# Second half of the query fusion behind step 0, other banks for the first Strassen pair, and three moved instructions

## What was changed

Only the first half of the query fusion, the bias of its four channel blocks and the transposes of token groups 0 to 3 now stand before unit 0. The second half, its bias and the transposes of groups 4 to 7 stand between the values and the layer-0 row of unit 0. The loads and the lists of ScalarE, VectorE and GpSimd follow that order. The first Strassen step takes banks 6, 1 and 7, and P2 comes before P3 in the first step of each group. `s2` goes one tile later, the weight sums of the second group one z step later, and at step 16 of each group GpSimd waits for the last `sum_t4`.

```diff
-            if t + 1 < NT and c == (3 if t else 4):
+            if t + 1 < NT and c == 4:
                 yield "s2", t + 1, 0
@@ pe_order
-            yield "P3", i
-            yield "P2", i
+            if i == i0:
+                yield "P2", i
+                yield "P3", i
+            else:
+                yield "P3", i
+                yield "P2", i
@@ bank_uses
+        elif i == 0:
+            use((what, i), {0: 6, 1: 1, 2: 7}[BANK_OF[what]])
@@ pe_prog
+        fuse("k", 0)
+        fuse("k", 1)
+        e.wait_ge(d_b16, 16)
+        fused_bias("k", ("bias", "k"), 0, 8)
+        fuse("q", 0)
+        fused_bias("q", ("bias", "q", 0), 0, 4)
+        for g in range(4):
             transpose_x(g)
...
+            if u == 0:
+                fuse("q", 1)
+                fused_bias("q", ("bias", "q", 1), 4, 8)
+                for g in range(4, 8):
+                    transpose_x(g)
+                for g in range(4, 8):
+                    emptied(e, ("xt", g))
             layer0(0, u)
@@ act_prog
         fuse_evac("k", 1)
-        fuse_evac("q", 0)
         ln_rstd(0, 0, 4)
-        e.wait_ge(r_nb, 1)
-        for g in range(4):
-            e.activation(xntm[g][:], xt[g][:], AF.Identity, scale=rstd[:, g:g + 1],
-                         bias=tcol("nb", g)).then_inc(r_xna, 1)
-        fuse_evac("q", 1, (0, 4, 5, 6, 7, 2))
-        ln_rstd(1, 4, 8)
-        for g in range(0, 8, 2):
-            xt_evac(g)
+        fuse_evac("q", 0, (0, 4, 5, 6, 7, 2))
+        xt_evac(0)
+        xt_evac(2)
...
         tanh_kq(0)
+        v_evac(0)
         whole_turns(0)
-        v_evac(0)
+        sin_cos(0)
+        ln_rstd(1, 4, 8)
+        fuse_evac("q", 1)
+        xt_evac(4)
+        xt_evac(6)
@@ VectorE's list
-        bias_add("k")
-        fuse_evac("q", 0)
-        for g in range(5):
+        bias_add("k", ("bias", "k"), 0, 8)
+        for g in range(4):
             ln_stats(g)
...
+        for g in range(4):
             ln_norm(g)
-        bias_add("q")
+        bias_add("q", ("bias", "q", 0), 0, 4)
...
+        xt_evac(1)
+        xt_evac(3)
+        fuse_evac("q", 0, (1, 3))
...
+        turns(0)
+        for g in range(4, 8):
+            ln_stats(g)
+        for g in range(4, 8):
+            ln_norm(g)
+        memory(0)
         diff0(0)
-        turns(0)
+        retrieve(0)
         diff0(1)
         diff0(2)
+        fuse_evac("q", 1)
+        bias_add("q", ("bias", "q", 1), 4, 8)
+        xt_evac(5)
+        xt_evac(7)
...
-                    if n == 2:
+                    if n == 3:
                         weight_sums(i0, (0,))
-                    if n == 3:
+                    if n == 4:
                         weight_sums(i0, (1,))
@@ pool_prog
-        e.wait_ge(d_xt[3], 16)
+        e.wait_ge(d_wT["q"][7], 32)
         load_v(0)
+        load_second("q")
         load_k0(0)
-        e.wait_ge(d_xt[5], 16)
         load_v(1)
...
+                if i == i0 + 16:
+                    e.wait_ge(r_t4, sums_at[gr, 1, 12])
                 if i < i0 + NP - 1:
                     weight_sum("S4", i + 1)
@@ sp_prog
-        e.wait_ge(d_wT["q"][7], 32)
-        for g in range(8):
+        e.wait_ge(d_wT["q"][5], 32)
+        for g in range(4):
             load_x(g)
-        full(e, ("bias", "q"))
+        e.wait_ge(d_wp["q"][1], 16)
+        for g in range(4, 8):
+            load_x(g)
+        full(e, ("bias", "q", 1))
```

More of the change, by code:

```diff
@@ L149, in bank_uses @@
     use(("bias", "k"), 0)
[L150 to L153, removed]
-    for g in range(8):
-        use(("xt", g), (4, 5, 6, 7, 1, 3, 6, 7)[g])
+    for dc in range(8):
+        use(("fuse", "q", 0, dc), dc)
+    use(("bias", "q", 0), 0)
+    for g in range(4):
+        use(("xt", g), 4 + g)
     for u in range(NU):
@@ L167, in bank_uses @@
         use(("v", u), 4 + u % 2)
+        if u == 0:
+            for dc in range(8):
+                use(("fuse", "q", 1, dc), dc)
+            use(("bias", "q", 1), 0)
+            for g in range(4, 8):
+                use(("xt", g), (2, 4, 5, 3)[g - 4])
         if u == U_SUM:
@@ L235, in build @@
              else O_H1 + 32768 + 4096 * (g - 8)) for g in range(NG)]
-    xntm = [sb(f"xntm{g}", [128, 1024], F16, O_TMP + 2048 * g) for g in range(8)]
+    xntm = [sb(f"xntm{g}", [128, 1024], F16, (O_TMP if g < 4 else O_H1) + 2048 * g) for g in range(8)]
     xntm += [sb(f"xntm{g}", [128, 1024], F16, O_RET + 28672 + 2048 * (g % 2)) for g in range(8, 10)]
@@ L314, in col @@
         return cols[:, C[nm] + i:C[nm] + i + 1]
-    T = dict(bk=0, bq=8, bwo=16, sg=24, ab=27, fin=30, sgh=31, tmp=32, lnv=48, nb=64)
+    T = dict(bk=0, bq=8, bwo=16, sg=24, ab=27, fin=30, sgh=31, tmp=32, lnv=48)
     def tcol(nm, i=0, n=1):
@@ L358, in build @@
     r_lnv, r_rstd, r_xntm = sem("r_lnv"), sem("r_rstd"), sem("r_xntm")
-    r_nb, r_xna = sem("r_nb"), sem("r_xna")
     r_turns, r_red, r_mul = sem("r_turns"), sem("r_red"), sem("r_mul")
@@ L428, in transpose_x @@
             ps = take(e, key).bitcast(F16)
[L429 to L432, removed]
+            e.wait_ge(r_xntm, g + 1)
             for c in range(8):
@@ L436, in transpose_x, with fuse, fused_bias @@
             mm.then_inc(filled[U[key][1]], 1)
-        for w in "kq":
+        def fuse(w, h):
             for kf in range(8):
-                e.wait_ge(d_wT[w][kf], 32)
+                if h == 0:
+                    e.wait_ge(d_wT[w][kf], 32)
+                elif kf % 2 == 0:
+                    e.wait_ge(d_wp[w][kf // 2], 16)
                 for dc in range(8):
-                    key = ("fuse", w, 0, dc)
+                    key = ("fuse", w, h, dc)
                     ps = take(e, key) if kf == 0 else bank(key)
-                    mm = e.matmul(ps, lhsT=wT[w][:, kf, dc * 128:dc * 128 + 128], rhs=wp[w][:, kf, 0:512],
-                                  start=(kf == 0), stop=(kf == 7))
+                    mm = e.matmul(ps, lhsT=wT[w][:, kf, dc * 128:dc * 128 + 128],
+                                  rhs=wp[w][:, kf, 512 * h:512 * h + 512], start=(kf == 0), stop=(kf == 7))
                     if kf == 7:
                         mm.then_inc(filled[U[key][1]], 1)
[L448 to L459, removed]
+        def fused_bias(w, key, c0, c1):
             ps = take(e, key)
-            for c in range(8):
+            for c in range(c0, c1):
                 for kf in range(8):
@@ L504, in pe_prog @@
             emptied(e, ("fuse", "k", 1, dc))
-            emptied(e, ("fuse", "q", 1, dc))
+            emptied(e, ("fuse", "q", 0, dc))
         for u in range(NU):
             tp, c, t = unit(u)
-            if u % 16 == 0:
-                for g in range(8 * tp, 8 * tp + 8):
+            if u == 0:
+                for g in range(4):
+                    emptied(e, ("xt", g))
+            if u == 1:
+                for dc in range(8):
+                    emptied(e, ("fuse", "q", 1, dc))
+            if u == 16:
+                for g in range(8, 16):
                     emptied(e, ("xt", g))
@@ L735, in act_prog @@
         emptied(e, ("bias", "k"))
-        emptied(e, ("bias", "q"))
+        emptied(e, ("bias", "q", 0))
         e.wait_ge(r_scal, 7)
         tanh_kq(0)
+        v_evac(0)
         whole_turns(0)
-        v_evac(0)
+        sin_cos(0)
[3 more added lines that the diff above has]
+        xt_evac(6)
         for u in range(NU):
+            if u == 1:
+                emptied(e, ("bias", "q", 1))
             if u == 5:
@@ L761, in act_prog @@
                 whole_turns(u + 1)
-            sin_cos(u)
+            if u:
+                sin_cos(u)
             if u + 1 < NU:
@@ L930, in ln_norm, with bias_add @@
                             op0=ALU.subtract, op1=ALU.mult).then_inc(r_xntm, 1)
-        def bias_add(w):
-            key = ("bias", w)
+        def bias_add(w, key, c0, c1):
             full(e, key)
-            e.tensor_tensor(tcol("b" + w, 0, 8), bank(key)[:, 0:8], cols[:, C["b" + w + "p"]:C["b" + w + "p"] + 8],
+            e.tensor_tensor(tcol("b" + w, c0, c1 - c0), bank(key)[:, c0:c1],
+                            cols[:, C["b" + w + "p"] + c0:C["b" + w + "p"] + c1],
                             op=ALU.add).then_inc(drained[U[key][1]], 1)
@@ L955, in dve_prog, with xt_evac @@
         fuse_evac("k", 1)
-        bias_add("k")
-        fuse_evac("q", 0)
-        for g in range(5):
+        bias_add("k", ("bias", "k"), 0, 8)
+        for g in range(4):
             ln_stats(g)
[L960 to L966, removed]
+        for g in range(4):
             ln_norm(g)
-        bias_add("q")
-        for g in range(1, 8, 2):
+        bias_add("q", ("bias", "q", 0), 0, 4)
+        def xt_evac(g):
             key = ("xt", g)
@@ L1038, in dve_prog @@
                     e.tensor_tensor(wo[:, kc, :], wor[:, kc, :], wsum[:], op=ALU.add).then_inc(r_woc, 1)
-            memory(u)
+            if u:
+                memory(u)
             if u + 3 < NU:
                 diff0(u + 3)
-            retrieve(u)
+            if u:
```

(15 more changed lines are left out.)

## The computation

```python
xn = layernorm(x)
key, value, query = xn @ Wk + bk, xn @ Wv + bv, xn @ Wq + bq
key_phase   = tanh(key @ Wkp + bkp) * phase_scale
query_phase = tanh(query @ Wqp + bqp) * phase_scale
mem_real = cumsum(value * cos(key_phase))      # in chunks of 64 tokens
mem_imag = cumsum(value * sin(key_phase))
ret = (mem_real * cos(query_phase) + mem_imag * sin(query_phase)) / sqrt(d)
attn = xn + (layernorm(ret) * g + b) @ Wo + bo  # d = 1024
# feed-forward: weights of k0, k1, k2 are +1 or -1
h = relu(s0 * (concat([xn, -xn]) @ w(k0))) * 2  # 4096
h = relu(s1 * (h @ w(k1))) * 2                  # 4096
out = x + attn + s2 * (h @ w(k2))               # 1024
```

## Baseline

| what | value |
| --- | --- |
| time, median of 3 runs | 1531.1 us (1531.05 to 1532.07) |
| profiled execution, time | 1530.77 us |
| its span on the slowest core | 1529.2 us |
| TensorE busy | 1489.9 us (97%) |
| VectorE, ScalarE, GpSimd busy | 1001.9, 510.0, 474.4 us |
| first half of the query fusion on TensorE | starts 47.18, lasts 14.28 us |
| second half of the query fusion on TensorE | starts 61.29, lasts 14.06 us |
| loads of x, first issue; its wait is for the last part of wqT | 59.51 us |
| keys of unit 0, keys of unit 1 start | 91.47, 101.79 us |
| a unit on TensorE: keys and queries, values, layer 0 | 3.62, 1.89, 3.62 us |
| VectorE: statistics of one group of 128 tokens (3 instructions, from start to start) | 1.70 us |
| VectorE: the three instructions of `memory` (multiply, scan, multiply) | 0.69, 2.29, 1.23 us |
| VectorE: `diff0`, `retrieve`, one evacuation of a fused block | 1.22, 0.68, 0.62 us |
| VectorE: `turns`; ScalarE: load of its table, `whole_turns` | 1.28; 1.28, 1.15 us |
| P1 and P5 of the first group, of the second (32 matmuls each) | 8.75, 7.07 us |
| VectorE: two quarters of the second `sum_t3` at step 16, alone, beside GpSimd's L1384 | 2.35, 6.22 us |

### One profiled run, no edit

How to read it: one execution, slowest core, us unless ns; L and a number is a source line. 1 busy time by engine, 2 the same in 40 slices (tenths; PEclk the granted TensorE clock), 3 DMA queues, 4 the chain that set the end, 5 groups by cost and what they waited for, 6 DMA issues and landing times.

```text
span 1529.2 us, 20412 instructions; the slowest of 8 cores (1526.1 to 1529.2 us)
## 1 busy us (share of the span) xinstructions
PE 1489.9 (97%) x7120; PEld 678.3 (44%) x7120; DVE 1001.9 (66%) x831; ACT 510.0 (33%) x635; POOL 474.4 (31%) x269
## 2 busy tenths in 40 slices
PE   6979999999999999999999999999999999999998
PEld 2444444444434444444444444444444444444444
DVE  1369987899895655657565755775566575655753
ACT  0168987788741212112121002562121121211000
POOL 6011211110592423324243332443233332423331
PEclk9989999999999999999999999999999999999999
DMA  9973446331252121212216873101211122113962
GB/s 128 204 177 56 64 64 112 56 56 29 95 168 66 58 69 49 66 48 69 72 46 170 233 176 113 42 15 59 73 49 66 49 70 68 51 69 99 270 165 83
DMA packets 68756, 140.38 MB, mean 92 GB/s; under 512 B 7088, under 2 KB 39216, under 8 KB 67760
## 3 DMA queue, kind: packets, MB, share of 16 engines
q1 hardware_dynamic: 45312, 99.21, 20.6%
q0 software_dynamic: 20896, 31.47, 14.3%
q10 hardware_dynamic: 2448, 8.39, 1.4%
HBM read 120.96 MB, written 32.77 MB: 101 GB/s over the span
## 4 chain that ended last, share of the span: by engine, by line
PE 89%; DMA 3%; DVE 3%; issue 2%; POOL 2%; ACT 1%; DVEq 0%; SPq 0%; ACTq 0%; POOLq 0%
PE ps L604 63%; PE ps L528 7%; PE ps L477 7%; PE ps L630 5%; PE ps L539 4%; DMA wqp_sb<-w_qp 2%; PE ps L552 2%; DVE t_sb L1135 1%; PE ps L489 1%; DMA xt<-x_tm 1%; DVE po L1061 0%; ACT rsq L726 0%; POOL wkT_sb L1346 0%; POOL wkp_sb L1347 0%; PE ps L434 0%
## 5 line engine op out<-in xcount | busy, mean ns | idle before, releaser
L1384 POOL TENSOR_TENSOR ws<-wg,ws 128x2048 fp8e4<-128x2048 fp8e4 x39 | 151.3, 3880 | 482.4 <-DVE ws L1088 482.4
L604 PE MATMUL ps<-t_sb,ws 128*128 128x512 f16 x1280 | 289.8, 379 | 2.3 <-DVE t_sb L1135 2.2
L1153 DVE TENSOR_TENSOR X<-ps,X 128x512 f32<-128x512 f32 x96 | 65.7, 685 | 290.4 <-PE ps L604 290.4
L604 PE MATMUL ps<-h1a_sb,wg 128*128 128x512 f16 x1024 | 232.8, 381 | 3.7 <-DVE po L1061 3.7
L604 PEld LDWEIGHTS ps<-t_sb,ws 128*128 128x128 fp8e4 x1280 | 125.0, 98 | 154.0 <-issue 3.7
L1379 POOL TENSOR_TENSOR ws<-wg 128x2048 fp8e4<-128x2048 fp8e4 x40 | 153.3, 3832 | 83.5 <-DVE wg L1067 54.1
L604 PEld LDWEIGHTS ps<-h1a_sb,wg 128*128 128x128 fp8e4 x1024 | 100.5, 98 | 126.2 <-issue 6.8
L604 PE MATMUL ps<-h1b_sb,ws 128*128 128x512 f16 x640 | 144.7, 379 | 1.8 <-ACT X L802 1.8
L604 PE MATMUL ps<-t_sb,w 128*128 128x512 f16 x640 | 144.7, 379 | 0.0
L604 PE MATMUL ps<-h1b_sb,wg 128*128 128x512 f16 x640 | 144.7, 379 | 0.0
L1067 DVE TENSOR_SCALAR wg<-wg 128x1536 int32<-128x1536 int32 x40 | 136.5, 3412 | 2.6 <-DMA wg<-k12t 2.5
(11 more groups left out here) (142 smaller groups left out, 1762.2 us busy)
## 6 DMA issues: line engine op xcount, KB each, us to landing
wg<-k12t SPq DMA_DIRECT2D x40, 768.0 KB, 4.5
w<-k12t SPq DMA_DIRECT2D x40, 256.0 KB, 4.7
xt<-x_tm SPq DMA_DIRECT2D x16, 512.0 KB, 10.6
acc_d<-ob SPq DMA_DIRECT2D x16, 512.0 KB, 3.4
accb<-acc_d SPq DMA_DIRECT2D x16, 512.0 KB, 5.3
accb<-x_fm POOLq DMA_DIRECT2D x16, 512.0 KB, 6.9
h_d<-st_c SPq DMA_DIRECT2D x60, 128.0 KB, 1.7
out_fm<-accb ACTq DMA_DIRECT2D x15, 512.0 KB, 5.0
```

The lines of the kernel that those rows point to most:

```text
L604: mm = e.matmul(ps, lhsT=w[:, kc, :], rhs=operand(nm, i, kc), start=(kc == 0 and nm in ("P1", "P2", "P5")), stop=(kc == 15), skip_group_ch ...
L1153: e.tensor_tensor(x[:], bank(key), x[:], op=ALU.add).then_inc(drained[U[key][1]], 1)
L1384: e.tensor_tensor(ws[g][:, 2, :], a12, ws[g][:, 0, :], op=ALU.subtract, saturate=False).then_inc(r_s34, 1)
```

## Measured

Slower: a run takes 0.87% more time than it did.

The changed kernel takes 1544.6 us (median; 1542.7 to 1544.7 in three of its four runs) against 1531.1 us: the ratio is 1.0087, with a 95% interval of 1.0073 to 1.0101, so it is slower by 13.5 us. The profiled execution has a span of 1543.2 us on its slowest core, 14.0 more than before; all eight cores lie between 1539.2 and 1543.2 us. TensorE is busy for 1494.3 us (1489.9 before): it does the same work, and its standstills and its slow stretches have grown.

What follows compares the result with a forecast made beforehand. TensorE was taken to set the time wherever fed, so its stalls were summed: about 11.5 us gained later, 13 lost at the start, +1.5 in all, giving 1532.5 us. The expected range was 1525 to 1538.

Steps and rivals of the forecast that it cites:

- The mechanism at the start: Before unit 1: VectorE's chain ahead of evacuating the second fusion half ends near 110 us; TensorE stands still some 10 us.
- The gain ahead of unit 0: Start: x loads come about 5 us earlier, group 3's statistics finish near 69, unit 0 starts near 75.5 us, not 91.5.
- The loss at the start: Up to the keys of unit 1: they start near 115 us, not 101.8, so 13 us lost.
- Together about 11.5 us: Later part, after the start: the gains from removed or hidden TensorE waits sum to about 11.5 us.
- the waits for `po`: First Strassen step: banks 6 and 7 are long free, so P1 need not wait 3.7 us for VectorE.
- for `X`: First step of each Strassen group: P2 before P3 hides both waits for ScalarE, 1.8 us.
- for `rsq`: The later `s2` hides a TensorE wait of 1.5 us.
- P1 and P5 take 7.07 us: First Strassen step: P1 and P5 take 7.07 us as in the second group, not 8.75, gaining 1.7 us more.
- Of the 2.2 lost at step 16 I count 1.4: Strassen step 16: 1.4 of 2.2 us lost is won, since GpSimd's sum for P3 now comes later too.
- The later weight sums [hide] 1.4: z products: putting the weight sums later hides 1.4 us of TensorE's wait.

## Looking back

### Why the prediction was wrong

The forecast was 1532.5 us, as a loss of 13 us at the start and a gain of 11.5 later. The measured time is 1544.6 us, 13.5 over the kernel before.

**The main cause.** The second half of the query fusion was put behind unit 0's values, but VectorE's share of its evacuation was put behind a list of other work. TensorE stood still for 9.5 us waiting for those banks, and layer 0 behind it ran slowly. With VectorE's list reordered and nothing else changed (statistics of groups 4 to 7 first, unit 0's memory last), that standstill vanished and the kernel took 1529.0 us, against 1529.7 us for the kernel before on the same chip, one run each. With the start of the old kernel and only the later parts of the change it took 1525.9 us against 1528.8 us.

**The mechanism at the start: right.** The prediction built VectorE's chain from values and turns over the statistics, the scale, normalizing, `memory(0)`, `diff0` and `retrieve` to the evacuation, and let TensorE stand still for about 10 us behind it. The trace has 9.5 and 1.3 us. With 7.3 us of the chain (unit 0's memory, `retrieve` and two of the `diff0`) put behind the evacuation, the standstill was 7.2 us shorter and the kernel took 1535.7 us against 1528.8 us for the one before.

**The gain ahead of unit 0: right in size.** Unit 0 was to start near 75.5 us; it started at 77.9 instead of 91.5. This is no gain by itself. TensorE had 14 us of fusion less to do before it, unit 0 came 13.6 us earlier, and TensorE stood still about as long as before: 7.1 and 3.6 us ahead of unit 0, against 5.7, 1.2 and 2.2.

**The loss at the start: mis-sized.** It was put at 13 us, and 17.6 were measured. Unit 0 started 2.4 us later than forecast (77.9 against 75.5). The loads are not the reason: the statistics of group 3 ended at 68.6 us, where near 69 was forecast. It was the step from there to unit 0, through scale, normalizing, transposes and evacuations, that took 9.3 us and not 6.5; its end was VectorE's evacuation of two fused banks behind the two copies of transposed groups, until 76.33 us. (The eight cores started unit 0 between 73.4 and 78.0 us, so the slowest core is a late one.) VectorE's chain, from the keys of unit 0 to its end, took 36.0 us (77.9 to 113.9), not 34.5: the keys and queries of unit 0 took 6.34 us and not 5.3, the wait for the scale 2.07 and not 1.8, and the two transposed groups 2.3 and not 1.4, as VectorE waited 0.96 us for the second. Layer 0 began 0.5 us behind the end of the chain. From the start of unit 0 to the keys of unit 1 this makes 2.0 us, and with unit 0's own lateness 4.4 of the 4.6. Each error was small, but all went the same way.

**The failed step: "Together about 11.5 us".** Only 3.6 us were won after the keys of unit 1 (1423.8 instead of 1427.4 us to the end of the span). The terms taken from waits that the change simply removed held: the waits for `po` (3.7 us), for `X` (1.8) and for `rsq` (1.5) are gone, and P1 and P5 take 7.07 us and not 8.75. Two terms had the wrong sign; what each cost by itself is read from the trace, what the two cost together was measured.

- "Of the 2.2 lost at step 16 I count 1.4": GpSimd's wait for the last `sum_t4` was to take most of TensorE's waits at that step away. The wait at step 16 went, but two waits of 2.3 us came at step 17, one in each group, and the first had matmuls slowed by 1.7 us behind it. The prediction had asked only whether GpSimd's sum would be late for P3. What it did not ask was what VectorE would be doing when that sum ran. It ran beside `code`, which took 4.33 us and not the 0.94 it took there before, and behind `code` stood the evacuation that P3 needed.
- "The later weight sums [hide] 1.4": putting VectorE's two weight sums one z step later was to take TensorE's wait in the z products away. The wait for `z_x` grew from 1.4 to 2.6 us, and the matmuls behind it took 3.30 us instead of 1.89. The first weight sum no longer waited for GpSimd (2.34 us before). But the second now came one z step later, and GpSimd's own sum, which had to wait 3.05 us for it, ran beside the `sum_t1` of a z step.

Here is that place in the timeline of the changed kernel, with the lines between them left out:

```profile
1015.14 4.62 POOL L1419 TENSOR_TENSOR ws<-wg,ws 128x2048 fp8e4<-128x2048 fp8e4 x1 [3.05 <-DVE ws L1120]
1015.99 4.32 DVE L1130 TENSOR_TENSOR h1a_sb<-h1a_sb 128x1024 f16<-128x1024 f16 x1
...
1023.56 3.48 DVE L1311 TENSOR_TENSOR z_x<-ps,z_x 128x1024 f32<-128x1024 f32 x3
...
1026.05 3.30 PE L650 MATMUL ps<-zt_sb,zq 128*128 128x512 f16 x8 [2.56 <-DVE z_x L1311]
```

`sum_t1` takes 0.69 us elsewhere and 4.32 us here, and the three additions that release TensorE's banks come in one late batch.

With just these two moves taken back, the kernel took 1534.6 us (one run), and the stretch after the keys of unit 1 took 1416.0 us, 11.4 less than before and 7.8 less than with them. That 11.4 meets the 11.5 of the forecast partly by luck: the other terms of the sum make 8.7 of it, and the waits at step 16 were 1.7 us shorter in that trace without the move that was to shorten them (0.5 against 2.2; on two other cores 0.9 and 2.0, against 1.1 and 1.2 on two others before). The start cost 17.6 us, more than those 11.4, so it alone makes the kernel slower; the two moves add 7.8 us to that.

In both places VectorE's instruction ended when GpSimd's had ended and the time that it takes alone had passed: 879.42 + 3.82 + 0.95 = 884.19 (it ended at 884.06), and 1015.14 + 4.62 + 0.69 = 1020.45 (1020.31). The Trainium skill, page SBUF — State Buffer, section "Who interferes with whom", says that GpSimd and VectorE share one pair of ports under an exclusive lock: VectorE in a two-port mode and GpSimd block each other for a whole instruction, and VectorE with two inputs in SBUF contends with a GpSimd instruction that reads SBUF. The trace agrees: both sums come out within 0.15 us.

With both reorderings of VectorE's list the start still took 2.9 us more than in the kernel before (57.5 against 54.6 us from the query fusion to the keys of unit 1). TensorE's waits in it were 3.2 us longer, so what is left is waiting and not slow matmuls.

Still open: whether that rest would go if VectorE evacuated its two banks of the first fusion half ahead of the copies, and what each of the two later moves costs in time without the other; the trace alone separates them.

### What to carry to other kernels

Here 14 us of work moved behind a wait brought what stood behind the wait 13.6 us forward and left the wait as long as it was. Such a move gains only if what is waited for comes early by more than the work that was moved; and in the list of each engine that must read out the moved results, the reading has to stand right where TensorE will ask for the bank. Put filler such as a unit's later arithmetic behind it, never ahead, and look for a second engine in the chain before moving: here half of one move came back as a wait for ScalarE.

Delaying one of two engines that hold each other up doesn't take their collision away: it moves it onto other work. Before delaying, list what the other engine does in the new place and what waits behind that. Here the two delays cost 7.8 us, where 2.8 were to be won.

### What the runs showed of the hardware

After each standstill at the start TensorE ran slowly. The stretches of the changed kernel, with the columns stretch, length, busy time of TensorE, weight load, VectorE, ScalarE and GpSimd, granted clock as a share of 2.4 GHz, DMA share, GB/s:

```profile
75.00:80.00 5.00, 2.09 (x6) 0.75 (x7) 1.32 (x3) 0.00 (x0) 0.00 (x0) 0.50 1.12 299
...
105.00:110.00 5.00, 0.00 (x0) 0.00 (x0) 5.00 (x7) 0.00 (x0) 2.38 (x5) 0.50 0.97 284
115.00:120.00 5.00, 5.00 (x18) 1.96 (x17) 1.81 (x5) 0.34 (x1) 0.00 (x0) 0.74 1.14 312
...
885.00:888.00 3.00, 2.79 (x8) 1.13 (x9) 0.72 (x2) 0.00 (x0) 3.00 (x1) 0.60 0.48 167
1474.00:1477.00 3.00, 3.00 (x16) 1.36 (x14) 0.18 (x1) 0.00 (x0) 3.00 (x2) 1.00 0.44 171
```

The granted clock is at its lower level (0.50, which is 1.2 GHz) in the gaps, and comes back while TensorE works; layer 0 of unit 0 took 5.18 us across the change of level and 3.61 us in the kernel without that gap. Behind a standstill of 2.27 us in the Strassen steps the granted clock was 0.60 once, and 16 matmuls took 5.30 us; behind the one of the same length in the second group it was 1.00, and they took 3.61 us.

In the kernel with the statistics of groups 4 to 7 ahead of `turns(0)`, a change of ScalarE's table from sine to logarithm cost 1.31 us from the end of the one to the start of the other, hardly more than the 1.28 us of the load: the last sine began at 87.23 us and took 1.15, the load began at 88.40, and the logarithm began at 89.69.
